# Output product and residual of the first 512 rows moved from the fourteenth unit of the first attention to its last slot

### What does this kernel compute?

```python
# x: (2, 1024, 128); four blocks, each followed by a layer norm
x = layernorm(x + attn0(x))          # attn0(x) = x + z @ Wout, so the sum is 2x + z @ Wout
x = layernorm(x + ffn0(x))           # two layers: local attention (8 heads, window 64) and gated MLP
x = layernorm(x + attn1(x))          # causal, 2 query heads, one key/value head, rotary
x = layernorm(x + ffn1(x))           # 8 experts, top 2

# attn0: 16 heads of 8, softmax over all 1024 keys
q, k, v = x @ Wq, x @ Wk, x @ Wv
z = softmax(q @ k.T / sqrt(8)) @ v   # per head
return x + z @ Wout
```

### Which lines change?

The transposes "zT" go from slot 113 to slot 124 and the output product with the residual "zo" from slot 115 to slot 127. In the lists of slot 127 "zo" comes behind the last maximum and the seventh z. Maxima 115 to 127 and the z between them thereby change places between the two pairs of banks, and two waits of the local attention's first tiles name other entries. The instructions are the same in number and kind.

```diff
--- before.py
+++ after.py
@@ -221,9 +221,8 @@
                 at(later, PER * (u + 1) + LEAD + PVLAG + late, "z", i)
         for i in range(2):
             at(soon, (5, 7)[i], "v", 0, i)
-        over = PER * (FIRST_HALF + 4) + LEAD + PVLAG + 3
-        at(soon, over, "zT", 0, 0)
-        at(later, over + 2, "zo", 0, 0)
+        at(soon, SLOTS - 4, "zT", 0, 0)
+        at(later, SLOTS - 1, "zo", 0, 0)
         SOON = [use for slot in range(BEGIN, END) for use in soon.get(slot, ())]
         LATER = [use for slot in range(BEGIN, END) for use in later.get(slot, ())]
         sturn = {use: k for k, use in enumerate(SOON)}
@@ -838,7 +837,7 @@
                 pe.wait_ge(b_res, max(n - 4, 0))
                 if n < FIRST_ROUND:
 
-                    pe.wait_ge(a_dve, lturn["max", SLOTS - 1] + 1)
+                    pe.wait_ge(a_dve, lturn["z", len(UNITS) // 2 - 2] + 1)
                     pe.wait_ge(b_h, n)
                 tr(bank[0 if n < FIRST_ROUND else 7][:, XT], x[:, t, :], ident[:, :]).then_inc(b_xT, 1)
 
@@ -867,7 +866,7 @@
                 b, l, j, t = tile(n)
                 pe.wait_ge(b_h, n + 1)
                 if not n:
-                    pe.wait_ge(a_dve, lturn["z", len(UNITS) // 2 - 2] + 1)
+                    pe.wait_ge(a_dve, lturn["zo", 0, 0] + 1)
                 pe.wait_ge(ld_layer[l], 16 * 15)
                 pe.wait_ge(b_qTc, max(n - 1, 0))
                 pe.wait_ge(b_sqq, n)
```

### What does the profiler show before the change?

The page is one execution under the profiler, slowest core; times in us unless marked ns, Lnnn a source line. Parts: engine busy times, 40 slices in busy tenths (PEclk is TensorE's granted clock), DMA queues, the critical chain, the costliest instruction groups (busy, mean ns, idle before and its releaser), DMA issues.

```text
span 454.9 us, 10917 instructions; the slowest of 8 cores (452.0 to 455.0 us)
## 1 busy us (share of the span) xinstructions
PE 424.9 (93%) x4134; PEld 250.6 (55%) x4134; DVE 382.2 (84%) x750; ACT 365.5 (80%) x816; POOL 192.4 (42%) x234
## 2 busy tenths in 40 slices
PE   7999999999999999999879999999988888989996
PEld 3443222222222232246557778787776777677996
DVE  3799999999999989859789999999999886786452
ACT  3659999999999989767668999999998896447552
POOL 0700000011111202467888888888887934221000
PEclk9999999999999999999999999999999999999999
DMA  7665774000000000003011103134441000000000
GB/s 193 158 192 198 235 214 138 7 1 1 2 2 1 1 2 2 0 3 93 23 25 25 25 14 123 32 117 117 117 117 25 14 1 2 1 0 1 2 6 7
DMA packets 21468, 25.49 MB, mean 56 GB/s; under 512 B 4868, under 2 KB 13872, under 8 KB 21004
## 3 DMA queue, kind: packets, MB, share of 16 engines
q1 hardware_dynamic: 20984, 24.60, 19.2%
q10 hardware_dynamic: 432, 0.20, 0.2%
HBM read 17.97 MB, written 3.80 MB: 48 GB/s over the span
## 4 chain that ended last, share of the span: by engine, by line
PE 40%; POOL 28%; issue 12%; ACT 10%; DVE 8%; DMA 1%; POOLq 0%; ACTq 0%; DVEq 0%
PE psum L323 11%; PE psum L359 9%; POOL b_ss L1321 8%; POOL b_r L1309 7%; POOL b_p L1301 6%; DVE a_mx L562 4%; ACT a_p L468 4%; POOL b_r L1336 3%; PE psum L340 3%; ACT a_q L493 3%; PE psum L1658 2%; POOL stat L1296 2%; PE psum L1671 2%; PE psum L1623 1%; PE psum L376 1%
## 5 line engine op out<-in xcount | busy, mean ns | idle before, releaser
L562 DVE TENSOR_REDUCE a_mx<-psum 128x1 f32<-128x1024 f32 x128 | 149.2, 1217 | 11.3 <-PE psum L359 10.6
L468 ACT ACTIVATE a_p<-psum 128x512 f32<-128x512 f32 x256 | 136.1, 598 | 9.4 <-PE psum L340 7.3
L340 PE MATMUL psum<-a_q,a_k 51*128 51x512 bf16 (+1 forms) x256 | 82.5, 391 | 3.1 <-ACT a_p L468 3.0
L323 PE MATMUL psum<-a_p,a_v 128*18 128x256 f32 x1024 | 82.3, 385 | 0.7 <-ACT a_oT L509 0.7
L359 PE MATMUL psum<-a_k,a_q 51*128 51x512 bf16 (+1 forms) x256 | 79.9, 390 | 1.5 <-DVE a_mx L562 1.4
L1051 ACT ACTIVATE b_p<-b_p,b_mx,b_ss 128x128 f32<-128x128 f32 x128 | 61.7, 484 | 3.2 <-POOL b_mx L1329 3.0
L622 POOL TENSOR_TENSOR a_mx<-a_mx 128x8 f32<-128x8 f32 x16 | 3.3, 203 | 139.0 <-DVE a_mx L562 139.0
L359 PEld LDWEIGHTS psum<-a_k,a_q 51*128 51x128 bf16 (+1 forms) x256 | 18.1, 105 | 55.5 <-DVE a_mx L562 32.6
L1321 POOL TENSOR_TENSOR b_ss<-b_ss,minus_half 128x16 f32<-128x16 f32 x16 | 46.7, 2917 | 2.7 <-DVE b_ss L1163 2.0
L1309 POOL TENSOR_TENSOR b_r<-b_t 128x512 f32<-128x512 f32 x32 | 40.7, 1272 | 4.7 <-DVE b_t L1131 4.7
L1301 POOL TENSOR_TENSOR b_p<-b_p,b_rd 128x512 f32<-128x512 f32 x32 | 33.2, 1040 | 21.4 <-DVE b_rd L1213 21.4
(11 more groups left out here) (230 smaller groups left out, 909.8 us busy)
## 6 DMA issues: line engine op xcount, KB each, us to landing
b_va<-b_v SPq DMA_DIRECT2D x30, 128.0 KB, 2.3
b_rot<-in_c_rot SPq DMA_DIRECT2D x2, 1024.0 KB, 11.2
b_kT<-in_fc_w SPq DMA_DIRECT2D x8, 256.0 KB, 4.0
a_k<-a_spread SPq DMA_DIRECT2D x7, 256.0 KB, 4.8
a_q<-a_spread SPq DMA_DIRECT2D x7, 256.0 KB, 5.0
a_spread<-a_split SPq DMA_DIRECT2D x12, 128.0 KB
b_wqkv<-in_wqkv SPq DMA_DIRECT2D x2, 768.0 KB
a_spread<-a_split SPq DMA_DIRECT2D x12, 96.0 KB
```

Of the source, the lines that this page charges most:

```text
L323: done = mm(bank[7][row:row + 2 * CELLS, cols], v[:, kt, UNITS[u][0] * UH + hh, :], probs[t % PROBS][:, cols], start=(not second and k0 == ...
L340: mm(out, krows[g][rows, kt * P:(kt + 1) * P], qrows[g][rows, q0:q0 + BANK], start=True, stop=True).then_inc(a_soon, 1)
L468: act.activation(probs[t % PROBS][:, :], out, ACTF.Exp, scale=1.0 / float(DH0) ** 0.5).then_inc(a_act, 1)
L562: vec.reduce_max(mx[u % 2][:, qt, hh, 0:1], psum[:, 2 * (k % 2):2 * (k % 2) + 2, :].rearrange("p a k -> p (a k)"), AXX).then_inc(a_dve, 1)
```

### What were the times without the change?

| | |
|---|---|
| median of 3 runs | 457.34 us (456.68 to 458.34) |
| profiled execution, its own time | 456.82 us |
| span of its slowest core (core 6) | 455.0 us |
| granted TensorE clock, cores 0 to 7 | 0.994 to 1.000 |
| TensorE matmul busy | 424.9 us (93%) |
| VectorE busy | 382.2 us (84%) |
| ScalarE busy | 365.5 us (80%) |
| GpSimd busy | 192.4 us (42%) |
| maxima, line 562 | 128 x 1217 ns = 149.2 us |
| exponentials, line 468 | 256 x 598 ns = 136.1 us |

### What did the forecast say?

The prediction took TensorE, VectorE and ScalarE as nearly level up to the last maximum, and TensorE as full behind it. Its terms, -1.5 + 0.5 + 0.65 + 1.09 = +0.7 us, added to 457.34 us, gave 458.0 us, range 456.7 to 459.3.

### What happened to the run time?

Run time stayed within half a per cent, up by 0.33%.

The changed kernel takes 458.67 us (median of 13 runs, 457.9 to 460.0), the kernel before 456.96 us in the same comparison. The ratio is 1.0033 with a 95% interval from 1.0019 to 1.0048: slower by 0.9 to 2.2 us. The profiled execution took 459.26 us, its slowest core (core 6 again) 457.5 us. One execution of the kernel before (502.4 us) and one of the kernel of experiment 1 (491.8 us, one die of it at a granted clock of 0.86 to 0.92) fell into a slower state, and the ratios leave them out.

A forecast was written before the change was run, and what follows sets the result against it.

The forecast's parts named there:

- Taking transposes, product and residual out of slots 113 and 115 saves 1.5 us of 1.75 us on the chain: In the old place: removing this work brings the last maximum forward by about 1.5 us.
- The transposes cost 0.5 us four slots before the end: In their new slot the transposes should cost some 0.5 us of the same balance between engines.
- The product waits 0.65 us for the last maximum: Behind the seventh z's transposes: TensorE stalls about 0.65 us for a bank that the last maximum frees.
- The product then costs its 1.09 us in full: After the stall: 1.09 us of product, which ScalarE cannot hide, with TensorE full in the stretch that follows.
- VectorE's statistics come about 1 us later and that costs nothing: After the last maximum: VectorE gets its statistics about 1 us later, but has 4.3 us to spare there.
- The sum: Whole change: -1.5 + 0.5 + 0.65 + 1.09 = +0.7 us.
- The time itself: Whole kernel: forecast 458.0 us, 8 times in 10 between 456.7 and 459.3 us.
- The chances: Whole kernel: faster by over 0.3% 0.07, within 0.3% 0.70, slower by over 0.3% 0.23.
- The strongest way to the other side: VectorE's 1.34 us of gaps go, later transposes fit into gaps, stall shrinks to 0.3 us: -2.0 + 1.4 gives 456.7 us.

The follow-up runs named there:

- experiment 1: The changed kernel with output product and residual one slot later, in slot 128 instead of 127: 457.37 us, ratio 1.0003 to the kernel before.

### Why was the prediction right, and where its terms were off?

The prediction said: the work taken out of slots 113 and 115 gains 1.5 us there, and is given back at the end with a stall on top, +0.7 us in all, 458.0 us in a range from 456.7 to 459.3. It was 458.67 us, inside the range. (Slots 113 and 115 are what the title calls the fourteenth unit; with eight slots to a unit, counted from 0, it has the number 14 and is the fifteenth.)

The distances used here are between results z: each z is what the value products of two units give, transposed by TensorE, and the moment when VectorE begins to reduce one is a marker. The old work stood between the fifth and the sixth z; the transposes now stand between the sixth and the seventh, product and residual between the seventh and the eighth.

The main cause of the slowdown is a wait that the new place creates. The output product needs a bank that VectorE's last maximum frees, and it stands directly behind the transposes of the seventh z. TensorE goes through its program in order and is idle until that maximum ends: 0.72 us by the profile, 0.79 us counted from the moment when the next product could have started. With product and residual just one slot later, behind one value product and two score tiles that need no such bank, the idle time is gone, the distance from the seventh z to the eighth falls by 0.80 us, from 23.39 to 22.58 us, and the whole kernel is level with the one before (ratio 1.0003, 0.9987 to 1.0019). The whole loss from the fifth z to the eighth is 0.94 us: 0.80 us for the wait, 0.13 us because the transposes cost more in their new place, and 0.01 us for the rest. The product with the residual costs 1.07 us in the old place and 1.08 us in the new one without the wait.

The Trainium skill, page "PSUM — Partial Sum Buffer", section "Engine vs sequencer instructions", says that matrix products start and complete in program order. This trace agrees: the value product that follows needs neither the bank nor the product's result, and in the kernel before it started 0.59 us after the transposes of the seventh z. After the change it is held up through the wait and starts at 182.27 us, 1.09 us after the product.

Step by step, each as the prediction had it and as the distances between the z give it:

- **Taking transposes, product and residual out of slots 113 and 115 saves 1.5 us of 1.75 us on the chain.** It saved 1.59 us, 0.09 us more. With the transposes alone put back, they took 0.52 us of it, so the product and the residual had cost 1.07 us. The 1.75 us of TensorE's work were thus almost wholly paid in that place too. Which engine charged them there was not separated: product and residual always moved together, and so did the transposes and their copy on ScalarE.
- **The transposes cost 0.5 us four slots before the end.** They cost 0.65 us, 0.13 us more than in their old place. Too small by 0.15 us.
- **The product waits 0.65 us for the last maximum.** The mechanism is right and the size 0.15 us too small: removing the wait gave 0.80 us. The forecast let the transposes end with their record, at about 179.5 us, and the wait end with the maximum. The next product had started at 179.44 us in the kernel before, 0.59 us after the transposes. After the change the maximum starts 0.11 us behind the transposes, takes 1.24 us, and the product starts 0.03 us behind it: 0.11 + 1.24 + 0.03 - 0.59 = 0.79 us.
- **The product then costs its 1.09 us in full.** It cost 1.08 us (21.50 us before, 22.58 us with the wait removed). Stall and product together were forecast as 1.74 us and measured as 1.88 us (21.50 to 23.38 us). That TensorE's work is paid in full there is also shown by writing the product twice: the second one adds 0.89 us on TensorE and lengthens the stretch by 0.89 us.
- **VectorE's statistics come about 1 us later and that costs nothing.** Both held. They start 1.00 us later, counted from the seventh z, and with 1.28 us of further work put ahead of them the distance to the eighth z stayed at 23.39 us. TensorE comes for the first normalised tile 1.48 us after it is ready.
- **The sum.** Forecast -1.5 + 0.5 + 0.65 + 1.09 = +0.7 us. From the distances -1.59 + 0.65 + 1.88 = +0.94 us, which is 0.21% of the time. Two terms of the cost, the transposes and the wait, were each 0.15 us too small, and the gain 0.09 us too small, which took back a part.
- **The time itself.** That 458.0 us came within 0.7 us of 458.67 us is in part luck. The forecast added its 0.7 us to 457.34 us; in the comparison the kernel before took 456.96 us, and the rise of the medians was 1.71 us, more than twice the forecast. Its interval, 0.9 to 2.2 us, leaves out +0.7 us and holds the 0.94 us of the distances.
- **The chances.** The likeliest case was within 0.3%, at 0.70. The first comparison gives 0.33%, which falls into the case of over 0.3% that had 0.23, but its interval from 0.19% to 0.48% lies on both sides of that bound. The kernel with the extra statistics, whose stretch is as long as that of the changed kernel, came out at 0.22% (0.07% to 0.36%). The distances give 0.21%, within the bound. The 0.8 us between 1.71 us and 0.94 us were not traced to any instruction. The start of the first attention varies by some 3 us from core to core, and in the profile after it is the slowest core that starts 1.87 us later than before. That is enough to hide them, but that they come from it is not shown.
- **The strongest way to the other side** was that all of VectorE's gaps close, the later transposes fit into gaps and the stall shrinks to 0.3 us. VectorE's gaps did narrow (it rose from 8.66 to 9.48 us busy in ten), but this is the same gain as the 1.59 us; the transposes cost 0.65 us, and the stall didn't shrink: the last maximum and the transposes of the seventh z start within 0.11 us of each other, as they did before.

The Trainium skill, page "Perfetto Trace Analysis", section "Identifying the Most-Contended Engine", warns that TensorE's busy share doesn't tell how near it is to its limit. No run here measures how near TensorE is to its limit. What the profile shows is that busy shares alone do not decide which engine sets the time: TensorE has 9.51 us busy of ten in a stretch where VectorE has 9.48. Behind the last maximum, two runs that added work decide between these two: 0.89 us more for TensorE were paid in full, and 1.28 us more for VectorE cost nothing. ScalarE, whose work follows TensorE's there on the chain that ended last, was not tried.

### What carries over to other kernels?

Work that is moved between two places where the engines are level costs about the same in both: here 1.07 and 1.08 us for the product with its residual, 0.52 and 0.65 us for the transposes. What differs is the wait in front of it. An instruction that needs a bank should not stand where its engine gets to it before the bank's reader has finished; put as much independent work of its own engine ahead of it as that reader still needs. Here one slot decided 0.80 us. And measure such a change between markers inside the trace: they repeated to 0.02 us on eight cores, while the start of the work differed by some 3 us from core to core.

### What did the runs show of the hardware?

The output product, four products of 128 x 128 x 128 in float32, appears as eight records. Between other work it delays the next instruction by 1.09 us (181.18 to 182.27 us, and in the old place 162.38 to 163.47 us); a second one directly behind it adds 0.89 us. The difference, some 0.2 us, would then be paid once per visit and not per product; this rests on one pair of runs. The length of a record isn't the price of the work either: the four transposes have a record of 0.66 us, and the next product starts 0.59 us after they do.

Three products of 128 x 128 x 512 in float32 near the start of the kernel took 2.98 us in one profile and 4.67 us in the other on the same core, with a granted clock of 1.00 in both. A difference of 1.7 us between two whole runs can come from there and have nothing to do with the change.
